# Inner units of the second experts and the shared expert cut as 128 and 48, the two short blocks in one bank

### What does this kernel compute?

```python
def _mlp(h, wg, wu, wd):
    return jax.nn.silu(h @ wg) * (h @ wu) @ wd
# F = 176 inner units, E = 16 experts, C = ceil(1.25 * 2 * N / E) = 320 rows each
expert_inputs = jnp.zeros((E, C, d), x.dtype).at[idx_flat, pos_c].add(x_pair)
expert_outputs = jax.vmap(_mlp)(expert_inputs, w_gate, w_up, w_down)
gathered = expert_outputs[idx_flat, pos_c] * (vals_flat * within)[:, None]
output_tokens = gathered.reshape(N, K, d).sum(axis=1)
return x + _mlp(x, sw_gate, sw_up, sw_down) + output_tokens.reshape(b, s, d)
```

### What was edited?

The 176 inner units are cut into a block of 128 and one of 48. Gate and up of the long block go to banks 0 and 1 with all 128 partitions. Gate and up of the short block share bank 2, the gate on partitions 0 to 47 and the up product on 64 to 111. Silu reads the gate at partitions 0 to 47 and writes at 64 to 111, so that HS, H and the short rows of the down weights lie on partitions 64 to 111. The down weights come in two DMAs for an expert instead of one.

```diff
 E1, F1 = 16, 176
-FT = F1 // 2
+FL = P
+FS = F1 - FL
+FO = 64
+LONG, SHORT, GATE = slice(0, FL), slice(FO, FO + FS), slice(0, FS)
 CAP = 320
...
     swg = sb("swg", [P, 2, F1])
-    swd = sb("swd", [FT, 2, P])
+    swd = sb("swd", [P, 2, P])
...
     wg1 = sb("wg1", [P, EB, 2, F1])
-    wd1 = sb("wd1", [FT, EB, 2, P])
+    wd1 = sb("wd1", [P, EB, 2, P])
...
     oid = sb("oid", [P, EB, CR], I32)
-    HS = sb("HS", [FT, 2, C])
-    H = sb("H", [FT, 2, 2, C])
+    HS = sb("HS", [P, 2, C])
+    H = sb("H", [P, 2, 2, C])
     YE = KF[:, 0:EB * CR * P].rearrange("p (b r d) -> p b r d", b=EB, r=CR)
...
         sp.dma_start(swg[:, 1, :], a["sw_up"]).then_inc(in_moe, 16)
-        sp.dma_start(swd[:], a["sw_down"].rearrange("(f p) d -> p f d", p=FT)).then_inc(in_moe, 16)
+        sp.dma_start(swd[:, 0, :], a["sw_down"][0:FL, :]).then_inc(in_moe, 16)
+        sp.dma_start(swd[SHORT, 1, :], a["sw_down"][FL:F1, :]).then_inc(in_moe, 16)
...
             sp.dma_start(wg1[:, b, 1, :], a["w_up"][bass.ds(e, 1)].rearrange("e d f -> (e d) f")).then_inc(w1_loaded[b], 16)
-            sp.dma_start(wd1[:, b, :, :],
-                         a["w_down"][bass.ds(e, 1)].rearrange("e (f p) d -> p (e f) d", p=FT)).then_inc(w1_loaded[b], 16)
+            sp.dma_start(wd1[:, b, 0, :], a["w_down"][bass.ds(e, 1), 0:FL].rearrange("e p d -> (e p) d")).then_inc(w1_loaded[b], 16)
+            sp.dma_start(wd1[SHORT, b, 1, :],
+                         a["w_down"][bass.ds(e, 1), FL:F1].rearrange("e p d -> (e p) d")).then_inc(w1_loaded[b], 16)
...
-        pe.wait_ge(in_moe, 16 * 12)
+        pe.wait_ge(in_moe, 16 * 13)
         for f in range(4):
...
+        def up_block(f, y):
+            return BK[y] if f == 0 else BK[2][(GATE, SHORT)[y], :]
+        def inner(f):
+            return (LONG, SHORT)[f]
+        def units(f):
+            return slice(FL * f, FL if f == 0 else F1)
         def up1(j, x, n, w):
...
             for y in range(2):
-                ins = pe.matmul(BK[2 * (j_parity(j)) + y][0:FT, 0:n], w(y), x, start=True, stop=True)
+                ins = pe.matmul(up_block(j % 2, y)[:, 0:n], w(y), x, start=True, stop=True)
             ins.then_inc(gu_ready, 1)
...
                 for f in range(2):
-                    ins = pe.matmul(BK[4 + c % 2][:, P * k:P * (k + 1)], H[:, c % 2, f, P * k:P * (k + 1)],
-                                    swd[:, f, :], start=(f == 0), stop=(f == 1))
+                    ins = pe.matmul(BK[4 + c % 2][:, P * k:P * (k + 1)], H[inner(f), c % 2, f, P * k:P * (k + 1)],
+                                    swd[inner(f), f, :], start=(f == 0), stop=(f == 1))
             ins.then_inc(shared_ready, 1)
-
-        def j_parity(j):
-            return j % 2
...
             for f in range(2):
-                up1(2 * c + f, XT[:, C * c:C * (c + 1)], C, lambda y, f=f: swg[:, y, FT * f:FT * (f + 1)])
+                up1(2 * c + f, XT[:, C * c:C * (c + 1)], C, lambda y, f=f: swg[:, y, units(f)])
             if c == 0:
...
                 for y in range(2):
-                    ins = pe.matmul(BK[2 * f + y][0:FT, 0:CAPN], wg1[:, b, y, FT * f:FT * (f + 1)],
+                    ins = pe.matmul(up_block(f, y)[:, 0:CAPN], wg1[:, b, y, units(f)],
                                     XET[:, b % 2, :], start=True, stop=True)
...
                 for f in range(2):
-                    ins = pe.matmul(BK[4 + b % 2][0:n, P * r:P * (r + 1)], H[:, b % 2, f, P * r:P * r + n],
-                                    wd1[:, b, f, :], start=(f == 0), stop=(f == 1))
+                    ins = pe.matmul(BK[4 + b % 2][0:n, P * r:P * (r + 1)], H[inner(f), b % 2, f, P * r:P * r + n],
+                                    wd1[inner(f), b, f, :], start=(f == 0), stop=(f == 1))
             ins.then_inc(ye_ready, 1)
...
         turn1(1, 32, 1)
-        gate_up1(0, 48, 0)
+        gate_up1(0, 64, 0)
         with pe.Fori(0, E1 // EB - 1) as i:
...
                 turn1((b + 1) % EB, 32 * i + (32 if u + 2 < EB else 64), e + 1)
-                gate_up1(b, 48 * i + (48 if u + 1 < EB else 96), e)
+                gate_up1(b, 64 * i + (64 if u + 1 < EB else 128), e)
                 down1(u, e - 1)
...
                 turn1((e + 1) % EB, 32 * E1 // EB, e + 1)
-            gate_up1(e % EB, 48 * E1 // EB, e)
+            gate_up1(e % EB, 64 * E1 // EB, e)
             down1((e - 1) % EB, e - 1)
...
             act.wait_ge(gu_ready, j + 1)
-            act.activation(HS[:, j % 2, :], BK[2 * (j % 2)][0:FT, :], ACT.Silu).then_inc(h_silu, 1)
+            act.activation(HS[(LONG, SHORT)[j % 2], j % 2, :], BK[2 * (j % 2)][(LONG, GATE)[j % 2], :], ACT.Silu)\
+                .then_inc(h_silu, 1)
...
                 act.wait_ge(gu_ready, e * 2 + (2 * NC + f + 1))
-                act.activation(HS[:, f, 0:CAPN], BK[2 * f][0:FT, 0:CAPN], ACT.Silu).then_inc(h_silu, 1)
+                act.activation(HS[(LONG, SHORT)[f], f, 0:CAPN], BK[2 * f][(LONG, GATE)[f], 0:CAPN], ACT.Silu).then_inc(h_silu, 1)
...
         dve.memset(selx[:], 0.0)
-        dve.wait_ge(in_moe, 16 * 12)
+        dve.wait_ge(in_moe, 16 * 13)
         dve.tensor_copy(ltrib[:], ltri[:])
...
                 dve.wait_ge(shared_ready, c - 1)
-            dve.tensor_tensor(H[:, c % 2, f, :], HS[:, f, :], BK[2 * f + 1][0:FT, :], ALU.mult).then_inc(h_done, 1)
+            r = (LONG, SHORT)[f]
+            dve.tensor_tensor(H[r, c % 2, f, :], HS[r, f, :], BK[1 + f][r, :], ALU.mult).then_inc(h_done, 1)
...
                     dve.wait_ge(ye_taken, e + 1)
-                dve.tensor_tensor(H[:, b % 2, f, 0:CAPN], HS[:, f, 0:CAPN], BK[2 * f + 1][0:FT, 0:CAPN],
+                r = (LONG, SHORT)[f]
+                dve.tensor_tensor(H[r, b % 2, f, 0:CAPN], HS[r, f, 0:CAPN], BK[1 + f][r, 0:CAPN],
                                   ALU.mult).then_inc(h_done, 1)
```

### Where does the old version spend its time?

One profiled execution on the slowest core, in us unless ns is written; L12 is line 12 of the kernel. 1 busy time (PEld: TensorE's weight loads), 2 busy tenths in 40 slices (PEclk: granted clock), 3 DMA queues, 4 the chain that ended last, 5 costly groups with the idle time before them and its releaser, 6 DMA issues.

```text
span 1159.2 us, 23108 instructions
## 1 busy us (share of the span) xinstructions
PE 987.0 (85%) x8512; PEld 454.5 (39%) x8544; DVE 901.0 (78%) x1369; ACT 766.3 (66%) x1525; POOL 232.6 (20%) x303
## 2 busy tenths in 40 slices
PE   6699969999999999999999997349999375779980
PEld 3222212222222222222222224349999353545660
DVE  6889958999999999999999995736777587643325
ACT  3269958999999999999999995314433554521333
POOL 8111000000000000000000000462333240173662
PEclk9679989999999999999999998559999697968995
DMA  4459990000000000000000001235776210012423
GB/s 136 147 171 239 157 132 10 15 15 16 1 15 16 15 1 16 15 14 3 15 15 2 1 1 48 69 121 172 218 231 182 72 38 1 11 37 57 127 72 109
DMA packets 83472, 79.10 MB, mean 68 GB/s; under 512 B 10122, under 2 KB 66847, under 8 KB 83367
## 3 DMA queue, kind: packets, MB, share of 16 engines
q1 hardware_dynamic: 76983, 64.92, 22.6%
q0 software_dynamic: 6096, 11.71, 3.6%
q10 hardware_dynamic: 288, 1.05, 0.3%
HBM read 46.99 MB, written 33.04 MB: 69 GB/s over the span
## 4 chain that ended last, share of the span: by engine, by line
PE 44%; ACT 28%; DVE 10%; issue 6%; POOL 5%; DMA 3%; SPq 2%; ACTq 0%; POOLq 0%; DVEq 0%
ACT E L1166 25%; PE PVp L779 12%; PE ST L768 11%; PE SM L907 5%; PE SM L1068 3%; PE PVp L916 2%; POOL xslots L587 2%; PE ST L1078 2%; DVE mx L1471 2%; PE ST L753 2%; DVE XS L1539 1%; PE ST L939 1%; PE ST L744 1%; SPq L396 1%; DVE stats L1524 1%
## 5 line engine op out<-in xcount | busy, mean ns | idle before, releaser
L1471 DVE TENSOR_REDUCE mx<-SM 128x1 f32<-128x1024 f32 x512 | 589.7, 1216 | 57.5 <-PE SM L726 57.5
L1166 ACT ACTIVATE E<-ST 128x512 f32<-128x512 f32 x1024 | 551.9, 601 | 57.2 <-PE ST L768 45.6
L726 PE MATMUL SM<-KG,QG 64*128 64x512 bf16 x1024 | 335.4, 395 | 21.5 <-DMA KG<-krows 17.1
L768 PE MATMUL ST<-Q,KG 64*128 64x512 bf16 x1024 | 323.0, 386 | 6.0 <-ACT E L1166 5.3
L779 PE MATMUL PVp<-E,Vw 128*32 128x256 f32 x4096 | 322.9, 393 | 0.4 <-ACT E L1166 0.4
L779 PEld LDWEIGHTS PVp<-E,Vw 128*32 128x32 f32 x4096 | 84.6, 108 | 191.3 <-ACT E L1166 174.2
L768 PEld LDWEIGHTS ST<-Q,KG 64*128 64x128 bf16 x1024 | 65.6, 93 | 233.7 <-ACT E L1166 197.5
L572 POOL TENSOR_SCALAR TM<-mx 128x16 bf16<-128x16 f32 x32 | 9.9, 309 | 606.8 <-DVE mx L1471 606.8
L587 POOL DMA_INDIRECT xslots<-XI,idx x64 | 63.4, 991 | 128.6 <-DVE idx L1611 110.3
L726 PEld LDWEIGHTS SM<-KG,QG 64*128 64x128 bf16 x1024 | 65.6, 94 | 49.0 <-DVE mx L1471 29.6
L907 PE MATMUL SM<-XT,W 128*128 128x128 f32 x624 | 77.9, 279 | 1.9 <-DMA W<-in_W1b 1.9
(11 more groups left out here) (300 smaller groups left out, 990.2 us busy)
## 6 DMA issues: line engine op xcount, KB each, us to landing
W<-in_W1a SPq DMA_DIRECT2D x39, 256.0 KB, 2.8
W<-in_W1b SPq DMA_DIRECT2D x39, 256.0 KB, 3.3
xslots<-XS SPq DMA_DIRECT2D x4, 2064.0 KB, 43.2
xslots<-XS SPq DMA_DIRECT2D x1, 3096.0 KB, 14.1
QG<-qrows SPq DMA_DIRECT2D x64, 48.0 KB
KG<-krows SPq DMA_DIRECT2D x64, 48.0 KB
XE<-xslots SPq DMA_DIRECT2D x39, 64.5 KB, 2.4
VF<-xslots SPq DMA_DIRECT2D x16, 129.0 KB, 2.2
```

The source lines that it names most:

```text
L726: ins = pe.matmul(SM[n % 2][:, C * h:C * (h + 1)], QG[g % GB][r, P * qt:P * (qt + 1)], KG[g % GB][r, aa % 2, C * h:C * (h + 1)], start=Tru ...
L768: pe.matmul(bank[:], KG[g % GB][r, aa % 2, P * k:P * (k + 1)], Q2[p % 2][r, :], start=True, stop=True).then_inc(st_ready, 1)
L1166: act.activation(E[s % NE][:, aa, :], ST[n % 3][:], ACT.Exp).then_inc(st_taken, 1)
L1471: dve.reduce_max(mx[p % 2][:, m // 4, aa:aa + 1], SM[n % 2][:], AX).then_inc(sm_taken, 1)
```

### How long did it take before?

| | |
|---|---|
| median of the runs | 1149.99 us |
| profiled execution, its own time | 1161.3 us |
| its span | 1159.2 us |
| TensorE busy in the span | 987.0 us (85%) |
| VectorE, ScalarE, GpSimd busy | 901.0, 766.3, 232.6 us |
| mean granted TensorE clock | 0.905 |
| gate and up matmuls of the experts (L1068), 128 instructions | 40.4 us busy, 461 ns mean |
| gate and up matmuls of the shared expert (L1028), 32 instructions | 19.6 us busy, 771 ns mean |

### What did the forecast say?

TensorE was taken to pace the 16-expert loop, with GpSimd next; at most 6.6 us there plus about 1 us from the first two experts made some 7 us, less a little for weight loads: 1143 us, range 1140 to 1148.

### Faster or slower?

Run time went up by 1.0%.

The changed kernel takes 1163.18 us (median of four runs, 1162.36 to 1165.71), beside 1150.38 us for the kernel before. The ratio is 1.0105 with a 95% interval of 1.0078 to 1.0133. The prediction was 1143 us, with a range of 1140 to 1148.

The account below looks back on a forecast made before the run.

Parts of the forecast that it names:

- The down projection keeps its count of instructions: Loop over the second experts: the down projection issues as many instructions as before; no added time was forecast for it.
- nothing else stood between: Expert loop on the chain: of the 4.37 us period only gate and up, 2.32 us, were named.
- The short pair overlaps and an expert loses one matmul, 0.5 to 0.58 us: Gate and up in the expert loop: short matmuls at columns 0 and 64 overlap, period falls to about 3.84 us.
- that may not hide: Weight loads of the short pair in the expert loop: a little taken off the saving of some 7 us.
- Little is gained in the shared expert: Shared expert: little gain, as the chain runs through GpSimd's scatters and their landing, not TensorE; no size given.
- GpSimd is the next limit at 3.81 us for each expert: Expert loop: three scatters per expert, 3 x 1.27 us; at most 6.6 us go from first to last scatter.
- The way to the other side: Pair doesn't overlap and the longer wait ahead of the loop lowers TensorE's clock longer: some 1152 us; slower had chance 0.06.
- a row of the attention stage: Attention stage: eight instructions of 128x32 and 256 columns, 379 ns each, end within 0.64 us, so disjoint column blocks overlap.

### Why was the prediction wrong?

**The main cause.** The split into 128 and 48 makes TensorE alternate between matmuls that use more than 64 rows and columns of its array and matmuls that use at most 64 of either, and it loses 0.15 to 0.20 us at each such change within the down product. There it now alternates at every matmul. The down products rose from 1.57 to 2.39 us for each expert; with the short block filled up with zero rows to 128 they took 1.67 us and the whole kernel was level with the kernel before (ratio 1.000, 0.9984 to 1.0017), while the changed kernel stood at 1.0105 and, measured again, at 1.0114.

**What a change costs.** In the trace, instructions of the down product start 0.11 us apart as long as the shape stays. After a change the first one starts 0.20 to 0.21 us behind its predecessor and the second one 0.21 us behind that (0.16 us where the weights have 64 columns): the load of the new weights, which otherwise runs behind the matmul ahead, begins only together with its own matmul. Before the change the first load of a down product began 0.27 us ahead of its matmul, and after it the two begin together. The Trainium skill, in its page "TensorEngine Tiling (Array Packing)", section "Key Properties", says: "Changing tiling mode (not just tile) drains the TensorE". The trace agrees: 96 and 80 rows alternate for nothing (down 1.57 us, ratio 0.9996), and 128 and 48 alternate for 0.82 us more. How much of the price is the load that isn't hidden is read from start times; no run took it apart.

**"The down projection keeps its count of instructions."** That is so, but I took the time to stay with the count, and this is the step that failed. Of the 4.37 us between two experts I had named only the 2.32 us of gate and up and said that nothing else stood between; the rest are the down product (1.47 us on the chain) and the transposes (0.57 us), TensorE's own too, and the down product is what grew. It has six changes of shape for each expert, where it has two with the short block filled up with zero rows, and the four more cost 0.72 us (2.39 against 1.67 us). Another 0.10 us is lost as down starts after the short pair (1.67 against 1.57 us). With the same instructions in another order, long blocks first, there are four changes, down fell to 2.00 us and the ratio to 1.0026.

**The short pair overlaps and an expert loses one matmul, 0.5 to 0.58 us.** The overlap is real and as large as forecast: with the short gate and up in banks of their own, on the same columns of the array, gate and up take 2.48 us, as a pair 1.95 us, 0.53 us less. But the same products with blocks of 96 and 80, or of 88 and 88 as before, take 2.23 us without any overlap, so that going to 48 columns and back costs 0.25 us and leaves 0.28 us of gain. I had set off weight loads "that may not hide" with about nothing. The sum for one expert is -0.53 + 0.25 + 0.82 = +0.54 us, and the period went from 4.36 to 4.91 us; over 15 experts that is the 8.2 us by which the loop grew.

**Little is gained in the shared expert, since the scatters on GpSimd set its end.** As a gain that would have held, but I didn't ask how much slower the stage could get before it mattered. TensorE had 1.9 us to spare there before its first transpose of the loop. Sixteen down instructions of a chunk took 1.78 us before the change (1042.98 to 1044.76) and take 3.34 us after it (1034.77 to 1038.11), both at the full clock, so that the loop's first transpose now starts 7.0 us after the first slot load instead of 2.7 us, 4.3 us later. With the 8.2 us of the loop, less 0.8 us at its end, that makes 11.7 us. With zero rows in the short block TensorE again waits 3.46 us for the slots.

**GpSimd is the next limit at 3.81 us for each expert.** It was never reached: the shortest period in any run was 4.19 us, with the short block filled up with zero rows, and there too, until the last two experts, the first scatter of each began 0.85 us after ScalarE's last copy, so that GpSimd waited for its rows. As TensorE got slower, GpSimd only waited longer, and its backlog at the end shrank by 0.8 us.

**The way to the other side.** I named a pair that doesn't overlap, and a clock that stays low for longer, at 1152 us. The pair did overlap. In the changed kernel the granted clock ahead of the loop is no lower than before: gate and up of the first expert run at 0.50 in both. The slower outcome that I should have priced is the change of shape. I had a row of the attention stage and took from it only that blocks overlap; the loop of the kernel before held the price already. There the first instruction of 64 columns in the down product starts 0.21 us after the last of 128, where the others start 0.11 us apart, and the loads for the transposes begin 0.17 us after the end of the load before them.

### What carries over to other kernels?

Before a matmul is cut so that a part of it can overlap, list the shapes in the order in which TensorE meets them and count the changes between more than 64 and at most 64 rows or columns, a short last group of rows included; here each cost 0.15 to 0.20 us in the down product, beside 0.22 us for a matmul without one. A pair of narrow matmuls saved 0.53 us and cost 0.25 us, so overlap by columns is worth it when matmuls of one shape are kept together. Where a contraction must be cut unevenly, keep both parts well above half of the array (96 and 80 cost nothing; 64 and 48 did), fill the short one with zero rows, or do all long ones first; and for a stage that is off the chain, look up its slack before its work is made dearer.

### What did the runs show of the hardware?

- Zero rows cost nothing here, and fewer rows can be dear: twelve down instructions took 1.67 us with 128 rows in each, and 2.39 us with 128 and 48 in turn.
- The price of a change depends on the width of the weights that come next: 0.20 us into 128 columns and 0.15 us into 64, as read from start times (0.195 and 0.145 us with one digit more), and it is the same for 128 and for 48 rows. With it three differences to the kernel with zero rows add up: four more changes in the changed down product, one of them into 64 columns, make 0.73 us (measured 0.72); two more with the long blocks first, one of them into 64 columns, make 0.34 us (measured 0.33); and in a chunk of the shared expert seven inside and 0.09 us at its end make 1.46 us (measured 3.34 - 1.89 = 1.45).
- The kernel before was not free of it: an expert has four such changes there, around its group of 64 rows in the down product and around the transpose of that group. Whether filling that group up would pay was not tried.
- The clock after the shared expert did not follow TensorE's idle time: with zero rows (idle for 3.46 us) and with the long blocks first (idle for 1.85 us) gate and up of the second expert took 3.74 us at a granted clock of 0.50; in the kernel before (idle for 1.88 us) they took 2.39 us at 1.00. In the changed kernel the clock fell to 0.50 at the same place though TensorE was recorded busy without a gap. What decides it stays open.
